# Routing stages of a four-layer model: another form of the threshold search and of the one-hot tables

## The chip, the cores and the metric

The kernel runs on one core of one Trainium2 chip. The metric is the device time of one execution in microseconds (us). A core has TensorE (PE, matrix products), VectorE (DVE), ScalarE (ACT), GpSimd (POOL), SyncE (SP, which here only issues transfers) and 16 DMA engines. Each engine follows its own instruction list, and the lists meet only at semaphores, which a program raises and waits for by hand here.

## The reference

4096 tokens of 256 numbers go through normalisation and these layers, each added to its input: a switch layer (each token to one of 8 experts), linear attention, the switch layer again, a top-two layer, causal attention, the top-two layer again. The change lies in how switch and top-two layers find which token goes where.

A switch layer takes for each token the expert with the largest softmax probability, and each expert keeps its first 256 tokens:

```
probs = softmax(x @ w_switch + b_switch);  routes = probs.argmax(-1)
pos = (cumsum(one_hot(routes), axis=0) * one_hot(routes)).sum(-1) - 1
keep = pos < 256;  slot = routes * 256 + pos
```

A top-two layer gives each token its two largest probabilities, scaled to a sum of one. Each expert then keeps the 640 tokens whose weight for it is largest (those with equal weight in order of token), runs them through its gated feed-forward net, multiplies by the weight and adds the result to the tokens' sums.

## The kernel before

The layers are stages. A stage is a block in which each engine runs its own list; it ends with a barrier of all engines, so nothing of the next stage starts before the last list of this one is done. Each of the four expert layers is a routing stage (`route_stage`, names `switch_a`, `switch_b`, `top_a`, `top_b` in the trace), then an expert stage, which loads weights and gathers its tokens by the tables that the routing has made.

Tokens lie as 32 tiles (NT) of 128 partitions. A routing stage normalises all tiles, has TensorE turn them and multiply by the router's weights, and turns the logits back, so that each partition has 32 x 8 logits (256 elements). VectorE does the rest nearly alone, and `link` makes each of its operations wait for the one before it: the maxima and one-hot choices, in a top-two stage also the gates.

The threshold search, only in top-two stages (lines 515 to 543 on VectorE, 446 to 452 on TensorE), finds for each of the 8 experts the largest number that at least 640 weights (`wt`) reach, two bits of its binary form in a round, 15 rounds. In a round `cand` gets three candidates per expert, one comparison writes `above` (3 x 256 elements in each partition), TensorE multiplies each third with a matrix of ones, which sums over the partitions, VectorE sums PSUM over the 32 tiles to `counts_of` (3 x 8), keeps the candidates that enough weights reach, and takes their maximum as `cur`. The loop is written as five turns of three rounds.

Behind it weights above the threshold are kept, those equal to it in order of token, and prefix sums give each kept token its slot. A slot number is a partition (`part`) and a column (`col`) of a table of 128 x NS (NS is 16 in a switch stage, 40 in a top-two stage). The table is made by products of one-hot matrices (lines 581 to 594 and 461 to 466): `part_hot` has for each of the KT tiles (32, or 64 in a top-two stage, where a token counts twice) a row mask of 128 x 128, `col_hot` three blocks of NS columns: one that says that the slot is taken (1 for the first choice, 2 for the second), one with the token's lane, one with its tile. TensorE adds up KT products in PSUM; a group of 8 starts when its 8 row masks are there. VectorE then works out `m.fetch`, `m.place` and, in a top-two stage, `m.slot`.

SyncE stores normalised tokens to memory during the stage. The order of all of it is that of the code; no planner moves anything.

## Time and profile before

| | us |
|---|---|
| median of 3 runs (lowest, highest) | 3862.62 (3859.47, 3871.78) |
| the profiled execution | 3866.74 |
| its span | 3865.0 |
| PE busy | 3192.4 (83%) |
| DVE busy | 2590.9 (67%) |
| ACT busy | 2006.4 (52%) |
| POOL busy | 566.8 (15%) |

Durations below come from the profiled execution. Busy time is an average over stages that have different limits, so a share of the whole span says little of a stage. The four routing stages and what follows them must be read in the timeline: a row there is one instruction or several of one kind in a row, and the text in brackets says how long its engine was idle before it and on whom it waited.

### The profile page before, as it was taken

The page shows a single profiled execution, that of the slowest core. Times are in us where ns is not written, and L with a number is a line of the kernel's source. Part 1 is how long each engine was busy: PE and PEld are TensorE (multiplying, and loading weights), DVE is VectorE, ACT ScalarE, POOL GpSimd, SP SyncE. Part 2 cuts the span into 40 slices and gives each one's busy share as a digit, 9 for nine tenths or more (in the row PEclk, how much of TensorE's full clock was granted, in tenths as well). Part 3 has the DMA queues.
Part 4 walks back from the last instruction along what each step waited for, and adds up shares of the span by engine and source line. Part 5 has one row for each costly group of instructions (what it writes and reads, how often), then busy time and mean ns, then how long its engine had stood idle before and what let it go on. Part 6 is the DMA issues. An engine that isn't in the chain of part 4 may idle for free. (4 is left out here: it accounts for less than half of the span.)

```text
span 3865.0 us, 79949 instructions
## 1 busy us (share of the span) xinstructions
PE 3192.4 (83%) x29468; PEld 2073.3 (54%) x29468; DVE 2590.9 (67%) x4095; ACT 2006.4 (52%) x4175; POOL 566.8 (15%) x589
## 2 busy tenths in 40 slices
PE   3957799639239996779999999999999999727998
PEld 3832688529129996424444444444444444407998
DVE  5666345667666564399878887898787774375654
ACT  3726344227114442208776777677776667504443
POOL 0310011303024331300000000000000000004442
PEclk7979799859559998959999999999898899858999
DMA  6424887254323332520000000000000000204342
GB/s 215 144 65 127 90 84 81 23 172 144 131 71 98 103 88 58 192 60 10 10 19 26 18 10 19 20 19 16 11 18 10 6 10 2 88 0 133 93 102 44
DMA packets 219629, 254.64 MB, mean 66 GB/s; under 512 B 21857, under 2 KB 181601, under 8 KB 219105
## 3 DMA queue, kind: packets, MB, share of 16 engines
q1 hardware_dynamic: 198368, 221.50, 22.0%
q0 software_dynamic: 20992, 29.42, 3.7%
q8 instruction: 186, 3.05, 0.3%
q14 instruction: 83, 0.67, 0.1%
HBM read 171.86 MB, written 78.97 MB: 65 GB/s over the span
## 5 line engine op out<-in xcount | busy, mean ns | idle before, releaser
L1839 DVE TENSOR_REDUCE attn_pmax<-attn_psS 128x2 f32<-128x1024 f32 (+3 forms) x1152 | 1289.1, 1135 | 228.5 <-PE attn_psS L1733 131.1
L1817 ACT ACTIVATE attn_prob<-attn_psS 128x512 f32<-128x512 f32 (+3 forms) x2304 | 1166.7, 562 | 510.6 <-PE attn_psS L1752 385.1
L1777 PE MATMUL attn_psO<-attn_prob,causal_values 128*17 128x256 f32 (+2 forms) x8464 | 688.4, 398 | 15.5 <-ACT attn_oT L1823 15.5
L1727 PE MATMUL attn_psS<-causal_K,causal_Q 50*128 50x512 f32 (+3 forms) x2304 | 588.7, 506 | 60.6 <-DVE attn_pmax L1839 47.0
L1752 PE MATMUL attn_psS<-causal_Q,causal_K 50*128 50x512 f32 (+3 forms) x2304 | 514.2, 437 | 20.2 <-ACT attn_prob L1817 18.2
L1727 PEld LDWEIGHTS attn_psS<-causal_K,causal_Q 50*128 50x128 f32 x2304 | 233.6, 195 | 523.0 <-issue 337.9
L1752 PEld LDWEIGHTS attn_psS<-causal_Q,causal_K 50*128 50x128 f32 x2304 | 246.4, 192 | 108.2 <-ACT attn_prob L1817 59.9
L1693 POOL MEMSET causal_Q<- 2x1024 f32 x64 | 60.5, 945 | 1521.9 <-PE attn_psS L1758 1477.4
L1777 PEld LDWEIGHTS attn_psO<-attn_prob,causal_values 128*17 128x17 f32 x8464 | 142.4, 96 | 262.4 <-issue 132.8
L2234 DVE TENSOR_TENSOR favor_a<-favor_psA,favor_mask 128x512 f32<-128x512 f32 x128 | 82.5, 686 | 133.6 <-PE favor_psA L2054 133.6
L667 PE MATMUL top_b_x_psG<-top_b_x_aTp,top_b_x_w1p 128*128 128x320 f32 x768 | 134.6, 311 | 3.0 <-DVE top_b_x_w1p L871 3.0
L667 PE MATMUL top_a_x_psG<-top_a_x_aTp,top_a_x_w1p 128*128 128x320 f32 x768 | 134.4, 311 | 3.1 <-DVE top_a_x_w1p L871 3.1
L667 PE MATMUL top_b_x_psU<-top_b_x_aTp,top_b_x_w1p 128*128 128x320 f32 x768 | 134.2, 310 | 0.0
L667 PE MATMUL top_a_x_psU<-top_a_x_aTp,top_a_x_w1p 128*128 128x320 f32 x768 | 134.0, 310 | 0.0
L833 ACT ACTIVATE top_b_x_sg<-top_b_x_psG 128x320 f32<-128x320 f32 x128 | 56.0, 437 | 145.5 <-PE top_b_x_psU L667 145.2
L905 DVE TENSOR_TENSOR last_x_normed<-top_b_x_sg,top_b_x_psU 128x320 f32<-128x320 f32 x128 | 62.3, 487 | 103.2 <-ACT top_b_x_sg L833 103.2
L833 ACT ACTIVATE top_a_x_sg<-top_a_x_psG 128x320 f32<-128x320 f32 x128 | 55.9, 437 | 145.1 <-PE top_a_x_psU L667 144.7
L905 DVE TENSOR_TENSOR x_normed<-top_a_x_sg,top_a_x_psU 128x320 f32<-128x320 f32 x128 | 62.3, 487 | 102.8 <-ACT top_a_x_sg L833 102.8
L667 PE MATMUL top_b_x_psY<-top_b_x_w2p,top_b_x_hidp 128*128 128x256 f32 x960 | 121.5, 285 | 0.0
L667 PE MATMUL top_a_x_psY<-top_a_x_w2p,top_a_x_hidp 128*128 128x256 f32 x960 | 121.5, 285 | 0.0
L667 PEld LDWEIGHTS top_b_x_psG<-top_b_x_aTp,top_b_x_w1p 128*128 128x128 f32 x768 | 118.8, 190 | 3.4 <-issue 3.4
L667 PEld LDWEIGHTS top_a_x_psG<-top_a_x_aTp,top_a_x_w1p 128*128 128x128 f32 x768 | 118.4, 189 | 3.4 <-issue 3.4
(628 smaller groups left out, 4975.1 us busy)
## 6 DMA issues: line engine op xcount, KB each, us to landing
x_normed<-in_L_ffn_w SPq DMA_DIRECT2D x32, 1024.0 KB, 6.3
qk_pairs<-causal_split_parts SPq DMA_DIRECT2D x32, 512.0 KB, 2.7
tokens<-x_normed SPq DMA_DIRECT2D x12, 1024.0 KB, 6.4
qk_parts<-favor_split_parts SPq DMA_DIRECT2D x32, 384.0 KB, 2.7
favor_qs<-qk_parts SPq DMA_DIRECT2D x96, 128.0 KB
favor_ks<-qk_parts SPq DMA_DIRECT2D x96, 128.0 KB
causal_Q<-qk_pairs SPq DMA_DIRECT2D x192, 64.0 KB, 2.3
causal_K<-qk_pairs SPq DMA_DIRECT2D x192, 64.0 KB, 2.3
```

Source lines behind the costliest of these rows:

```text
L667: last = nc.tensor.matmul(out, parts_l[k][sl], parts_r[k][sr], start=(first and k == 0 and i == 0), stop=(final and k == n - 1 and i == 2))
L833: nc.scalar.activation(sg[:, j % 2, :], psG[:, j % 2, 0:W], ACT.Silu).then_inc(s.gated, 1)
L905: nc.vector.tensor_tensor(prod[:, j % PR, :], sg[:, j % 2, :], psU[:, j % 2, 0:W], ALU.mult).then_inc(s.done, 1)
L1693: pool.memset(Q[n % QR][64 * b + MAX_ROW:64 * b + MAX_ROW + 2].bitcast(F32), 0.0)\
L1727: mm = nc.tensor.matmul(psS[:, banks[b], 0:w], Q[n % QR][stack, p, qt * P:(qt + 1) * P], K[stack, ring, p, 0:w], start=True, stop=c < i, s ...
L1752: mm = nc.tensor.matmul(psS[:, banks[b], q0:QB], K[stack, ring, p, k0:k0 + P], Q[n % QR][stack, p, q0:QB], start=True, stop=not diagonal, ...
L1777: mm = nc.tensor.matmul(psO[32 * h:32 * h + DH + 1, q0:q1], V[:, kt, g * G + h, :], prob[:, prob_unit(n, kt) % PR, h, q0:q1], start=first, ...
L1817: nc.scalar.activation(prob[:, k % PR, 2 * p + b, q0:QB], psS[:, banks_of[ev][b], q0:QB], ACT.Exp, scale=DH ** -0.5).then_inc(s.st_done, 1)
L1839: nc.vector.tensor_reduce(pmax[:, n % 2, qt * G + 2 * p:qt * G + 2 * p + 2, c], psS[:, banks_of[ev][0]:banks_of[ev][0] + 2, 0:w], AX.X, AL ...
L2234: nc.vector.tensor_tensor(a[:, 8 * half + b:8 * half + 8:2, :], psA[:, b], bc(mask[:].unsqueeze(1), [P, 4, P]), ALU.mult)\
```

## The change

The search turns `wt` once by two TensorE transposes into `wt_rows`, where a partition holds weights of one expert only: partition p has expert p mod 8 and 256 tokens. A candidate is then one number per partition. Three scalar comparisons of 256 elements, each with its sum as a second output, replace the wide comparison; one matmul of 3 columns with `same_expert` (1 where two partitions have the same expert) replaces the three with ones and the reduction behind them. When the loop is done, the 8 thresholds are turned into a row again.

In all four stages `col_hot` gets two blocks in place of three: lane, and tile number plus one, where the second choice's tiles go on from 33 to 64, so that this one number says taken, tile and choice. ScalarE makes the lane block from `in_col`, while VectorE makes the tile block. Row masks are made by one scalar operation per tile with bf16 lane numbers, in place of one operation for 8 tiles. Two more small operations take the number apart at the end.

```diff
+            wt_rows = sb("wt_rows", [P, NT * E])
+            apart = sb("apart", [P, P], I32)
+            same_expert = sb("same_expert", [P, P], BF16)
...
+                if top2:
+                    pool.iota(apart[:], pattern=[[1, P]], base=P, channel_multiplier=-1).then_inc(s.apart_made, 1)
...
+                act.wait_ge(s.table_made, 3)
+                act.wait_ge(s.cols_made, 1)
+                nc.scalar.activation(col_hot[:, :, 0, :], in_col[:], ACT.Copy, scale=lane[:]).then_inc(s.lane_hot, 1)
...
                 if top2:
+                    pe.wait_ge(s.wt_made, 1)
+                    rows = wt[:].rearrange("p t e -> p (t e)")
+                    for h in range(2):
+                        last = nc.tensor.transpose(psW[:, h * P:(h + 1) * P], rows[:, h * P:(h + 1) * P], m.ident[:])
+                    last.then_inc(s.wt_turned, 1)
                     with pe.Fori(0, ROUNDS // 3) as turn3:
                         for i in range(3):
-                            pe.wait_ge(s.asked_bit, turn3 * 3 + (i + 1))
-                            for k in range(3):
-                                last = nc.tensor.matmul(psB[:, k, :], m.ones[:], above[:, k], start=True, stop=True)
-                            last.then_inc(s.counted_bit, 1)
-                    pe.wait_ge(s.asked_bit, ROUNDS + 1)
+                            pe.wait_ge(s.asked_bit, turn3 * 9 + (3 * i + 3))
+                            nc.tensor.matmul(psB, same_expert[:], counts_of[:], start=True, stop=True)\
+                                .then_inc(s.counted_bit, 1)
+                    pe.wait_ge(s.row_made, 1)
+                    nc.tensor.transpose(psE, found_at[:], m.ident[0:E, 0:E]).then_inc(s.row_turned, 1)
...
+                    if c == 0:
+                        pe.wait_ge(s.tile_hot, 1)
+                        pe.wait_ge(s.lane_hot, 1)
...
+                if top2:
+                    dve.wait_ge(s.apart_made, 1)
+                    link(nc.vector.tensor_scalar(apart[:], apart[:], E - 1, None, ALU.bitwise_and))
+                    link(nc.vector.tensor_scalar(same_expert[:], apart[:], 0.0, None, ALU.is_equal))
                 dve.wait_ge(s.made, 3)
+                dve.wait_ge(s.table_made, 3)
+                link(nc.vector.tensor_copy(lanes_b[:], lanes[:]))
                 dve.wait_ge(s.turned_back, 1)
...
+                    dve.wait_ge(s.wt_turned, 1)
+                    link(nc.vector.tensor_copy(wt_rows[:], psW))
                     with dve.Fori(0, ROUNDS // 3) as turn3:
                         for i in range(3):
                             step = turn3 * (3 * turn) + i * turn
-                            nc.vector.tensor_tensor(cand[:].bitcast(U32), bc(cur[:].bitcast(U32), four),
-                                                    bc(m.bits[:], four), ALU.bitwise_or).then_inc(s.bit_step, 1)
+                            nc.vector.tensor_tensor(cand[:].bitcast(U32), bc(cur[:].bitcast(U32), [P, 4]), bits,
+                                                    ALU.bitwise_or).then_inc(s.bit_step, 1)
                             dve.wait_ge(s.bit_step, step + 1)
-                            nc.vector.tensor_tensor(above[:], bc(wt[:].unsqueeze(1), each), bc(cand[:, 1:4, :].unsqueeze(2), each),
-                                                    ALU.is_ge).then_inc(s.asked_bit, 1)
+                            for k in range(3):
+                                nc.vector.tensor_scalar(above[:, k, :], wt_rows[:], cand[:, k + 1:k + 2], 0.0, ALU.is_ge, ALU.add,
+                                                        accum_out=counts_of[:, k:k + 1]).then_inc(s.asked_bit, 1)
...
-                            nc.vector.tensor_reduce(counts_of[:], psB.rearrange("p k (t e) -> p k e t", e=E), AX.X,
-                                                    ALU.add).then_inc(s.bit_step, 1)
...
+                    nc.vector.tensor_copy(found_at[:], bc(cur[0:E], [E, P])).then_inc(s.row_made, 1)
+                    dve.wait_ge(s.row_turned, 1)
+                    link(nc.vector.tensor_copy(found_row[:, 0, :], psE))
...
-                link(nc.vector.tensor_scalar(col_hot[:, :, 1, :], col_hot[:, :, 0, :], lane[:], None, ALU.mult))
-                link(nc.vector.tensor_tensor(col_hot[:, :, 2, :], col_hot[:, :, 0, :],
-                                             bc(tile_of[:].unsqueeze(2), hots_of), ALU.mult))
-                if top2:
-                    link(nc.vector.tensor_scalar(col_hot[:, NT:, 0, :], col_hot[:, NT:, 0, :], 2.0, None, ALU.mult))
+                nc.vector.tensor_tensor(in_col[:], bc(lanes[:, 0:NS].unsqueeze(1), hots_of),
+                                        bc(col[:].unsqueeze(2), hots_of), ALU.is_equal).then_inc(s.cols_made, 1)
+                dve.wait_ge(s.cols_made, 1)
+                nc.vector.tensor_tensor(col_hot[:, :, 1, :], in_col[:], bc(tile_of[:].unsqueeze(2), hots_of), ALU.mult)\
+                    .then_inc(s.tile_hot, 1)
                 for c in range(0, KT, FETCH):
-                    nc.vector.tensor_tensor(part_hot[:, c:c + FETCH, :], bc(lanes[:].unsqueeze(1), [P, FETCH, P]),
-                                            bc(part[:, c:c + FETCH].unsqueeze(2), [P, FETCH, P]), ALU.is_equal)\
-                        .then_inc(s.hot, 1)
+                    for j in range(c, c + FETCH):
+                        last = nc.vector.tensor_scalar(part_hot[:, j, :], lanes_b[:], part[:, j:j + 1], None, ALU.is_equal)
+                    last.then_inc(s.hot, 1)
```

VectorE, one round inside the search of the first top-two stage, before. A row is a line, an operation, what it writes and reads, and the output's shape:

```order
L525 TENSOR_TENSOR top_a_cand<-top_a_cur,bits 128x32
L527 REGISTER_ALU
L528 TENSOR_TENSOR top_a_above<-top_a_wt,top_a_cand 128x768
L530 TENSOR_SCALAR bits<-bits 128x4
L532 REGISTER_ALU
L533 TENSOR_REDUCE top_a_counts_of<-top_a_psT 128x24
L535 REGISTER_ALU
L536 SCALAR_TENSOR_TENSOR top_a_cand<-top_a_counts_of,top_a_cand 128x24
L539 REGISTER_ALU
L540 TENSOR_REDUCE top_a_cur<-top_a_cand 128x8
```

And the same place now, with `same_expert` and the matmul of 3 columns on TensorE between lines 559 and 563:

```order
L553 TENSOR_TENSOR top_a_cand<-top_a_cur,bits 128x4
L555 REGISTER_ALU
L557 TENSOR_SCALAR top_a_above,top_a_counts_of<-top_a_wt_rows,top_a_cand 128x256 x3
L559 TENSOR_SCALAR bits<-bits 128x4
L561 REGISTER_ALU
L562 REGISTER_ALU
L563 SCALAR_TENSOR_TENSOR top_a_cand<-top_a_psT,top_a_cand 128x3
L566 REGISTER_ALU
L567 TENSOR_REDUCE top_a_cur<-top_a_cand 128x1
L568 REGISTER_ALU
```

The wide comparison has become three (x3), the reduction of PSUM is gone from between the matmul and the product, and every operation but the comparisons has 4 elements or fewer.

VectorE, the tail of the same stage, from the columns' one-hot block on, before:

```order
L582 TENSOR_TENSOR top_a_col_hot<-top_a_lanes,top_a_col 128x64x40
L584 TENSOR_SCALAR top_a_col_hot<-top_a_col_hot,top_a_lane 128x64x40
L585 TENSOR_TENSOR top_a_col_hot<-top_a_col_hot,top_a_tile_of 128x64x40
L588 TENSOR_SCALAR top_a_col_hot<-top_a_col_hot 128x32x40
L590 TENSOR_TENSOR top_a_part_hot<-top_a_lanes,top_a_part 128x1024 x8
L594 COPY top_a_found<-top_a_psT 128x120
L595 SCALAR_TENSOR_TENSOR top_a_token<-top_a_found 128x40
L597 CAST top_a_fetch<-top_a_token 128x40
L599 TENSOR_SCALAR top_a_goes<-top_a_found 128x40
L600 SCALAR_TENSOR_TENSOR top_a_choice<-top_a_goes,top_a_token 128x40
L602 TENSOR_SCALAR top_a_goes<-top_a_found 128x40
```

And now:

```order
L611 TENSOR_TENSOR top_a_in_col<-top_a_lanes,top_a_col 128x2560
L614 TENSOR_TENSOR top_a_col_hot<-top_a_in_col,top_a_tile_of 128x64x40
L618 TENSOR_SCALAR top_a_part_hot<-top_a_lanes_b,top_a_part 128x128 x64
L621 COPY top_a_found<-top_a_psT 128x80
L622 TENSOR_SCALAR top_a_choice<-top_a_found 128x40
L623 SCALAR_TENSOR_TENSOR top_a_goes<-top_a_choice,top_a_found 128x40
L625 TENSOR_SCALAR top_a_goes<-top_a_goes 128x40
L626 SCALAR_TENSOR_TENSOR top_a_token<-top_a_goes,top_a_found 128x40
L628 CAST top_a_fetch<-top_a_token 128x40
L630 SCALAR_TENSOR_TENSOR top_a_choice<-top_a_choice,top_a_token 128x40
L632 TENSOR_SCALAR top_a_goes<-top_a_found 128x40
L633 TENSOR_TENSOR top_a_place<-top_a_choice,top_a_goes 128x40
```

Two operations on the column blocks are gone, eight row mask operations have become 64 smaller ones, and `choice` and two forms of `goes` are worked out ahead of `token` and the table `fetch`.

## Rows read from the trace of the kernel before

**Rows 1.** The page's first line.
```profile
span 3865.0 us, 79949 instructions
```

**Rows 2.** Windows: length, busy time per engine, granted TensorE clock, DMA share, GB/s.
```profile
1033.00:1089.00 56.00, 12.33 (x45) 4.23 (x45) 39.32 (x96) 0.00 (x0) 0.00 (x0) 0.50 0.00 0
1089.00:1127.00 38.00, 9.88 (x70) 6.35 (x70) 30.98 (x57) 0.26 (x1) 0.00 (x0) 0.50 0.01 2
3391.00:3446.00 55.00, 12.32 (x45) 4.24 (x45) 38.71 (x91) 0.00 (x0) 0.00 (x0) 0.50 0.00 0
55.00:61.00 6.00, 2.01 (x32) 1.48 (x32) 5.23 (x10) 0.00 (x0) 0.00 (x0) 0.50 0.00 0
```

**Rows 3.** Timeline, first top-two search: start, duration, engine, line, operation.
```profile
1037.28 0.19 DVE L525 TENSOR_TENSOR top_a_cand<-top_a_cur,bits 128x32 uint32<-128x32 uint32 x1
1037.50 0.96 DVE L528 TENSOR_TENSOR top_a_above<-top_a_wt,top_a_cand 128x768 bf16<-128x768 f32 x1
1038.38 0.16 DVE L530 TENSOR_SCALAR bits<-bits 128x4 uint32<-128x4 uint32 x1
1038.52 0.82 PE L451 MATMUL top_a_psT<-top_a_above,ones_bf 128*128 128x256 bf16 x3 [2.73 <-DVE top_a_above L528]
1039.38 0.96 DVE L533 TENSOR_REDUCE top_a_counts_of<-top_a_psT 128x24 f32<-128x768 f32 x1 [0.83 <-PE top_a_psT L451]
1040.37 0.18 DVE L536 SCALAR_TENSOR_TENSOR top_a_cand<-top_a_counts_of,top_a_cand 128x24 f32<-128x24 f32 x1
1040.59 0.21 DVE L540 TENSOR_REDUCE top_a_cur<-top_a_cand 128x8 f32<-128x32 f32 x1
1040.83 0.19 DVE L525 TENSOR_TENSOR top_a_cand<-top_a_cur,bits 128x32 uint32<-128x32 uint32 x1
```

**Rows 4.** Timeline, before and behind the same loop, and one transpose.
```profile
1033.09 0.43 DVE L519 MEMSET bits<- 128x1 uint32 x4
1033.73 0.19 DVE L525 TENSOR_TENSOR top_a_cand<-top_a_cur,bits 128x32 uint32<-128x32 uint32 x1 [0.20 <-DVE bits L519]
...
1088.58 0.42 DVE L544 TENSOR_TENSOR top_a_keep<-top_a_wt,top_a_cur 128x256 f32<-128x256 f32 x1 [0.21 <-DVE top_a_cur L540]
...
1104.42 0.42 PE L458 MATMUL top_a_psC<-ident,top_a_gates 128*64 128x128 f32 x1 [7.82 <-DVEq L575]
```

**Rows 5.** Timeline, tail of the first top-two stage, VectorE.
```profile
1105.37 2.83 DVE L582 TENSOR_TENSOR top_a_col_hot<-top_a_lanes,top_a_col 128x2560 bf16<-128x2560 f32 x1
1108.23 0.89 DVE L584 TENSOR_SCALAR top_a_col_hot<-top_a_col_hot,top_a_lane 128x2560 bf16<-128x2560 bf16 x1
...
1112.01 0.49 DVE L588 TENSOR_SCALAR top_a_col_hot<-top_a_col_hot 128x1280 bf16<-128x1280 bf16 x1
1112.54 9.17 DVE L590 TENSOR_TENSOR top_a_part_hot<-top_a_lanes,top_a_part 128x1024 bf16<-128x1024 f32 x8
...
1122.79 0.28 DVE L594 COPY top_a_found<-top_a_psT 128x120 f32<-128x120 f32 x1 [1.07 <-PE top_a_psT L465]
```

**Rows 6.** Timeline, tail of the first switch stage, VectorE.
```profile
53.43 0.35 DVE L584 TENSOR_SCALAR switch_a_col_hot<-switch_a_col_hot,switch_a_lane 128x512 bf16<-128x512 bf16 x1
...
54.55 4.63 DVE L590 TENSOR_TENSOR switch_a_part_hot<-switch_a_lanes,switch_a_part 128x1024 bf16<-128x1024 f32 x4
...
59.78 0.21 DVE L594 COPY switch_a_found<-switch_a_psT 128x48 f32<-128x48 f32 x1 [0.60 <-PE switch_a_psT L465]
```

**Rows 7.** One tile's instructions: line, form, ns least/median/most, first and last start.
```profile
L465 PE MATMUL switch_a_psT<-switch_a_col_hot,switch_a_part_hot x32: 214/215/223, 55.8 to 59.5; 128*128 128x48 bf16 x32
```

**Rows 8.** The same for line 180; and the scan, from the timeline.
```profile
L180 DVE TENSOR_SCALAR x_normed<-x_stream,top_a_mean,top_a_rstd x32: 397/405/412, 1004.8 to 1014.8; 128x256 f32<-128x256 f32 x32
...
1092.40 0.69 DVE L371 TENSOR_TENSOR_SCAN top_a_lg<-top_a_restart,top_a_scanned 128x256 f32<-128x256 f32 x1
```

**Rows 9.** Timeline, ScalarE, in the first top-two stage.
```profile
1020.13 0.27 ACT L191 COPY top_a_turned<-top_a_psR 128x128 f32<-128x128 f32 x1 [0.44 <-PE top_a_psR L221]
...
1022.57 0.42 ACT L426 ACTIVATE top_a_ex<-top_a_ex 128x256 f32<-128x256 f32 x1 [0.88 <-DVE top_a_ex L481]
```

More of the change, by code:

```diff
@@ L333, in route_stage @@
         col_u, col = sb("col_u", [P, KT], U32), sb("col", [P, KT])
-        lane, lanes = sb("lane", [P, 1]), sb("lanes", [P, P])
+        lane, lanes, lanes_b = sb("lane", [P, 1]), sb("lanes", [P, P]), sb("lanes_b", [P, P], BF16)
         tile_of = sb("tile_of", [P, KT])
         part_hot = sb("part_hot", [P, KT, P], BF16)
-        col_hot = sb("col_hot", [P, KT, 3, NS], BF16)
-        found = sb("found", [P, 3, NS])
+        col_hot = sb("col_hot", [P, KT, 2, NS], BF16)
+        in_col = sb("in_col", [P, KT, NS], BF16)
+        found = sb("found", [P, 2, NS])
         token, goes = sb("token", [P, NS]), sb("goes", [P, NS])
@@ L514, in _ @@
                                                         op0=ALU.add, op1=ALU.add))
+                    nc.vector.nop().then_inc(s.wt_made, 1)
                     link(nc.vector.memset(cur[:], 0.0))
@@ L519, in _ @@
                         link(nc.vector.memset(m.bits[:, k, :], float(k << 28)))
-                    four = [P, 4, E]
-                    each = [P, 3, NT, E]
+                    bits = m.bits[:].rearrange("p k o -> p (k o)")
+                    dve.wait_ge(s.wt_turned, 1)
+                    link(nc.vector.tensor_copy(wt_rows[:], psW))
                     with dve.Fori(0, ROUNDS // 3) as turn3:
@@ L593, in _ @@
                 dve.wait_ge(s.hot, KT // FETCH + 1)
                 link(nc.vector.tensor_copy(found[:], psF))
-                link(nc.vector.scalar_tensor_tensor(out=token[:], in0=found[:, 2, :], scalar=float(P),
-                                                    in1=found[:, 1, :], op0=ALU.mult, op1=ALU.add))
+                link(nc.vector.tensor_scalar(choice[:], found[:, 1, :], float(NT), None, ALU.is_gt))
+                link(nc.vector.scalar_tensor_tensor(out=goes[:], in0=choice[:], scalar=-float(NT), in1=found[:, 1, :],
+                                                    op0=ALU.mult, op1=ALU.add))
@@ L597, in _ @@
+                link(nc.vector.tensor_scalar(goes[:], goes[:], -1.0, 0.0, ALU.add, ALU.max))
+                link(nc.vector.scalar_tensor_tensor(out=token[:], in0=goes[:], scalar=float(P),
+                                                    in1=found[:, 0, :], op0=ALU.mult, op1=ALU.add))
                 link(nc.vector.tensor_copy(m.fetch[:], token[:]))
-                link(nc.vector.tensor_scalar(goes[:], found[:, 0, :], -1.0, 0.0, ALU.add, ALU.max))
-                link(nc.vector.scalar_tensor_tensor(out=choice[:], in0=goes[:], scalar=float(T), in1=token[:],
+                link(nc.vector.scalar_tensor_tensor(out=choice[:], in0=choice[:], scalar=float(T), in1=token[:],
```

34 lines of the change are left out of this document (17 added, 17 removed).

## The prediction

> **What bounds the kernel now.** I read the page first: one core, a span of 3865.0 us [rows 1]. Then the windows by stage. The change touches only the four routing stages, two of the one-expert kind and two of the top-two kind, and of these a search loop and a tail. In both, the windows show a machine that does one thing at a time: in the search of the first top-two stage TensorE is busy for 12.33 of 56 us, ScalarE and GpSimd for nothing, the DMA share is 0.00, and VectorE has 39.32 us; the second search reads alike, and so do the tails [rows 2]. No store is still running at the end of a stage. What stands on this chain is on the end of the kernel, one for one: the stage closes with a barrier, and only then do weights and tokens of the experts start to load.
>
> Then the timeline of one round of the search [rows 3]. VectorE makes candidates (0.19), compares 768 elements (0.96), TensorE sums them over the partitions in three matmuls (0.82 from first start to last end), VectorE reduces 768 elements of PSUM (0.96), takes the product (0.18) and the maximum (0.21), and the next candidate starts 3.55 us after the last. The gaps are 0.03 to 0.05 us. The shift of the bit table lies under the matmuls. Each stage has 15 rounds; from the first candidate to the instruction behind the loop it is 54.85 us [rows 4], which is 15 x 3.55 and 0.36 us at each of four loop turns. The second stage has the same loop.
>
> **Costs read off the rows.** VectorE at one element per cycle: 2560 elements take 2.83 us, 768 take 0.96 [rows 3, 5]; so 1.04 ns for an element and 0.16 us around them. At four per cycle, bf16 in and out: 512 elements 0.35 and 2560 elements 0.89 [rows 5, 6], so 0.26 ns for an element and 0.22 us around them with a scalar read per partition; the 1280 elements of the next operation, whose scalar is a constant, take 0.49, which leaves 0.16. A per-partition scalar thus costs 0.06 us. Without a wait between them, eight comparisons of 1024 elements start every (9.17 - 1.22) / 7 = 1.136 us, 0.07 more than their elements.
>
> **The search, per round.** The matmuls now have 3 columns in place of 256. Of the 0.39 us of one short matmul the columns are most of the part above about 0.18 (in the switch stage 48 columns take 0.215) [rows 7]; I take 0.18, so 0.64 us go. The reduction of 768 elements goes whole, 0.96 and its gap. The three small operations shrink to 0.163, 0.161 and 0.177. All that is not counting is then 0.163 + 0.03 + 0.05 + 0.18 + 0.04 + 0.161 + 0.035 + 0.177 + 0.035 = 0.87 us.
>
> The comparison becomes three, each over 256 elements, with a per-partition scalar and a sum as second output. No row shows an operation with such a sum. Elements at one per cycle 0.267, 0.07 between starts, 0.06 for the scalar: 0.395 each, and 0.09 until the last has ended, 1.28 for three. Something must also bring the sum out; I take 0.07 each, the gap between starts seen in rows 5, together 1.49 us. The lower end is two elements per cycle and a free sum: 3 x 0.262 + 0.09 = 0.88. The upper end is two cycles for each element, as the only running sum in the trace has it (256 elements in 0.69 [rows 8]), with every sum waiting for the operation before it: 3 x (0.75 + 0.16) = 2.73. I choose 1.49, since plain reductions and comparisons both stand at one per cycle in rows 3.
>
> By the Trainium skill (VectorE: DVE Perf Modes, section "Two Vector instructions with no wait between them") an operation that also writes its accumulator is two instructions, and SBUF — State Buffer, in its rules on the shared port pair, leaves that form out of the modes that use both ports. No run here shows either yet. By them the lower end is out, and the sum stays as chosen.
>
> The round becomes 0.87 + 1.49 = 2.36 in place of 3.55: 1.19 less, 17.9 for 15 rounds, 35.7 for both stages.
>
> **Around the search.** Added ahead of it: two transposes of 128 x 128 on TensorE, which start beside the five memsets (0.6 us) and end with them (one transpose is 0.42 [rows 4]), and the copy of 256 elements out of PSUM, 0.42 and a gap, less the 0.20 that the first candidate waited anyway: +0.3. Behind it: a copy of 8 x 128 (0.19), a transpose of 8 columns (0.25), a copy back (0.17) and four gaps: +0.8. Together +1.1 per stage. The bf16 copy of the lane numbers and the two operations that make the same-expert matrix stand where VectorE waits for the logits, and are hidden.
>
> **The tail of a top-two stage.** Gone: the multiplication by the lane, 0.89, and the doubling, 0.49, each with a gap: -1.46. The lane product goes to ScalarE, beside the tile product of 2.82. ScalarE takes 0.27 for 128 elements and 0.42 for 256 [rows 9], so 1.2 ns for an element, at most 3.1 us for 2560. Its cover is 2.82 plus the first eight row masks, 1.3: nothing is late; without this cover it would be 3.1 per stage.
>
> The 64 row masks were eight operations; now they are 64 of 128 bf16 elements: 0.033 for the elements, 0.07 between starts, 0.06 for the scalar, 0.16 each. Of the scalar's price between unwaited operations the only row is the normalising one: 32 with two such scalars, 404 ns each, their starts 10.0 us apart in all, 0.323 each [rows 8]. That is two elements per cycle and both scalars paid (0.133 + 0.07 + 0.12), or one per cycle and scalars free (0.267 + 0.06). The 404 ns speak for the first (0.133 + 0.16 + 0.12 = 0.41, against 0.427 to 0.55 for the second). So 64 x 0.16 = 10.2, the last end 0.09, and TensorE's last group with 80 columns for 120, 0.83 in place of the 1.08 between the last mask and the copy: 11.15 in place of 10.25 (from 1112.54 to 1122.79 [rows 5]): +0.9. The other end is 0.094 each: -3.3. The Trainium skill (VectorE: DVE Perf Modes, section "The TRN2 errata") gives 58 cycles and the elements by their rate, with no price for such a scalar. By it a mask costs 0.094 and the kernel would win 12.6 us more, which is that other end. The rows of this case stand against it here only by the one duration.
>
> Behind the masks there are two more small operations: +0.4. The sum per top-two stage: -17.9 + 1.1 - 1.46 + 0.9 + 0.4 = -17.0.
>
> **A switch stage.** -0.39 for the lane product, +0.41 for two small operations, 32 masks at 0.16 with the shorter last group 5.78 in place of 5.23 [rows 6]: +0.55. Together +0.57, or -1.6 at 0.094 a mask.
>
> **Sum.** 2 x (-17.0) + 2 x 0.6 = -32.8 us. The profiled execution took 3866.74, 4.1 above the median of 3862.62; its 3834 answers to a median of 3830.
>
> **Rivals.** What is not the counting adds 3 us to the kernel; so with C for a round's counting the change is 30 x (0.87 + C - 3.55) + 3.
> - Counting at two per cycle, its sum free: C = 0.88, -51 us, 3812; with masks at 0.094 even 3799. For it: a scalar operation in f32 seems to run at two per cycle (the 404 ns). Against it: a sum is a chain over the elements, and the reductions run at one.
> - Each sum waits until its comparison has left the pipe, and is itself a full small operation: C = 3 x (0.485 + 0.16) = 1.94, -19 us, 3843. For it: small linked operations all take 0.16 or more in these rows. Against it: unwaited operations overlap.
> - The sum runs at two cycles per element, its read-out overlapped: C = 2.28, -9 us, 3853. The scan's row speaks for it; a scan depends on two operations per element, and a sum on one.
> - Slower: both of these at once. C = 2.73, so the round is 3.60, and the change is +4.5 us, 3867. It turns at C = 2.58, 0.86 us for one count. It must reach 1.0 us to be slower by more than 0.3%. Nothing but the scan's row speaks for it.
>
> **Chances.** Forecast (C from 1.25 to 1.75) 0.58, cheap counting 0.14, waiting sums 0.18, two cycles 0.07, slower 0.03. A measurement here tells about 0.3% from no change, 11.6 us. The first three lie beyond it (0.90); the fourth and half of the last within (0.08); the rest slower (0.02). The range goes from 3806 (cheap counting, partly with cheap masks) to 3848 (waiting sums, dear masks, and a few us of spread between runs).
>
> **What would show it.** In the changed profile: a round 2.36 us from candidate to candidate; three counts 1.49 from first start to last end; the matmul with 3 columns 0.18; the masks 0.16 apart; the search 37 us in place of 54.85; ScalarE's lane product over before the first matmul of the tail. I am wrong if the counts stand 0.6 us apart or more, if the masks stand 0.1 apart, or if the experts' stages change their length, since the sum takes these as untouched.

## The result, and the profile after

| | before | after |
|---|---|---|
| median of 20 executions each | 3855.03 us | 3832.42 us |
| lowest and highest | 3830.28, 3885.82 | 3805.84, 3867.44 |
| profiled execution, its span | 3866.74, 3865.0 | 3805.84, 3804.1 |
| mean granted clock of TensorE in it | 0.886 | 0.897 |

The ratio of the times is 0.9936, with a 95% interval from 0.9911 to 0.9961: the kernel is faster by 0.4 to 0.9%. The ratios here leave out executions more than 1.5% above the fastest of the same kernel, while the medians and the fit below hold all of them. The forecast was 3830. That it stands within 3 us of the median says little, since the lowest and the highest execution of one kernel lie 1.5% apart. The four routing stages say more, since their searches and tails stand at a granted clock of 0.50 before ([rows 2]) and after. First the top of the page of the changed kernel, then the first search in its timeline, from the transposes ahead of it, through the second round, to the instruction behind the loop (columns as in [rows 3]):

```profile
span 3804.1 us, 80199 instructions
PE 3143.0 (83%) x29414; PEld 2057.8 (54%) x29414; DVE 2573.2 (68%) x4399; ACT 2013.4 (53%) x4179; POOL 566.0 (15%) x591
PEclk7979799859659998959999999999999989858999
...
1033.92 0.69 PE L461 MATMUL top_a_psT<-ident,top_a_wt 128*128 128x128 f32 x2 [11.91 <-DVEq L543]
...
1034.11 0.44 DVE L546 MEMSET bits<- 128x1 uint32 x4
1034.72 0.42 DVE L549 COPY top_a_wt_rows<-top_a_psT 128x256 f32<-128x256 f32 x1 [0.17 <-PE top_a_psT L461]
1035.34 0.16 DVE L553 TENSOR_TENSOR top_a_cand<-top_a_cur,bits 128x4 uint32<-128x4 uint32 x1 [0.20 <-DVE top_a_wt_rows L549]
...
1037.59 0.16 DVE L553 TENSOR_TENSOR top_a_cand<-top_a_cur,bits 128x4 uint32<-128x4 uint32 x1
1037.79 0.48 DVE L557 TENSOR_SCALAR_CACHE_REDUCE top_a_above<-top_a_wt_rows,top_a_cand 128x256 bf16<-128x256 f32 x1
1038.19 0.09 DVE L557 DVE_READ_ACCUMULATOR top_a_above<-top_a_wt_rows,top_a_cand 128x1 bf16 x1
1038.19 0.48 DVE L557 TENSOR_SCALAR_CACHE_REDUCE top_a_above<-top_a_wt_rows,top_a_cand 128x256 bf16<-128x256 f32 x1
...
1038.99 0.09 DVE L557 DVE_READ_ACCUMULATOR top_a_above<-top_a_wt_rows,top_a_cand 128x1 bf16 x1
...
1039.14 0.18 PE L466 MATMUL top_a_psT<-top_a_counts_of,top_a_same_expert 128*128 128x3 bf16 x1 [2.06 <-DVE top_a_above L557]
1039.45 0.16 DVE L563 SCALAR_TENSOR_TENSOR top_a_cand<-top_a_psT,top_a_cand 128x3 f32<-128x3 f32 x1 [0.29 <-PE top_a_psT L466]
...
1039.83 0.16 DVE L553 TENSOR_TENSOR top_a_cand<-top_a_cur,bits 128x4 uint32<-128x4 uint32 x1
...
1070.61 0.21 DVE L569 COPY top_a_found_at<-top_a_cur 8x128 f32<-8x128 f32 x1 [0.21 <-DVE top_a_cur L567]
...
1071.39 0.43 DVE L573 TENSOR_TENSOR top_a_keep<-top_a_wt,top_a_found_row 128x256 f32<-128x256 f32 x1
```

A round takes 1039.83 - 1037.59 = 2.24 us, where [rows 3] have 3.55. Each counting comparison lasts 0.48, but the next starts 0.40 behind it, and the read-out of its sum (0.09) starts together with the next comparison, so it costs no time of its own. From the first candidate to the instruction behind the loop it is 35.27 us instead of 54.85 [rows 4].

The tail of the same stage, one tile's operations and then the timeline around them:

```profile
1088.18 2.83 DVE L611 TENSOR_TENSOR top_a_in_col<-top_a_lanes,top_a_col 128x2560 bf16<-128x2560 f32 x1
...
1091.10 2.43 ACT L440 ACTIVATE top_a_col_hot<-top_a_in_col,top_a_lane 128x2560 bf16<-128x2560 bf16 x1 [3.16 <-DVE top_a_in_col L611]
...
L618 DVE TENSOR_SCALAR top_a_part_hot<-top_a_lanes_b,top_a_part x64: 247/250/251, 1093.8 to 1104.0; 128x128 bf16<-128x128 bf16 x64
...
1105.08 0.24 DVE L621 COPY top_a_found<-top_a_psT 128x80 f32<-128x80 f32 x1 [0.81 <-PE top_a_psT L485]
...
1107.17 0.20 DVE L635 TENSOR_TENSOR top_a_slot<-top_a_token,top_a_goes 128x40 uint32<-128x40 f32 x1
1110.26 0.39 SPq L725 DMA_DIRECT2D x_normed<-in_L_ffn_wg  x1
```

ScalarE has made the lane product by 1093.53, before the first mask of 1093.79: hidden. The 64 masks start (1104.0 - 1093.8) / 63 = 0.162 apart. From the first column comparison to the copy it is 16.90 us, against 1122.79 - 1105.37 = 17.42 in [rows 5].

Stage by stage, from the first statistic of the normalisation to the first weight load of the experts, in the two profiled executions (us; the first piece of a stage alone moves by 1 either way between profiles):

| | switch a | switch b | top-two a | top-two b | sum |
|---|---|---|---|---|---|
| before | 54.59 | 53.26 | 136.12 | 137.06 | 381.03 |
| after | 54.43 | 54.01 | 118.46 | 119.96 | 346.86 |

The routing lost 34.2 us where 32.8 were forecast. Counted only behind that first piece (in a top-two stage from the last operation on `wt`, in a switch stage from the first column comparison), the changes are +0.9, +0.9, -17.8 and -17.1, together -33.1. But the two profiled executions are 60.9 apart. Almost all of the other 27 is in the attention, whose code is the same. Two windows of the same work, from its first score matmul to its last, in the kernel before and then in the kernel after (columns as in [rows 2]):

```profile
1641.90:3330.00 1688.10, 1604.20 (x15396) 699.75 (x15396) 1340.17 (x1363) 1182.87 (x2357) 53.45 (x57) 0.93 0.06 16
```

```profile
1625.70:3286.60 1660.90, 1577.24 (x15396) 692.68 (x15396) 1339.31 (x1363) 1183.16 (x2357) 53.43 (x57) 0.95 0.06 17
```

The same 15396 matmuls, and VectorE and ScalarE as busy as before, but the granted clock was 0.95 and not 0.93, and the stretch took 27.2 us less. None of this is work that the change touches, and the experiments had to show whether the clock comes with the change.

### The profile page after: what moved, and what is told of

It reads as the page before. It is cut to its first block and busy times, and to the rows that moved or that the text cites. A ratio compares the mean times of both kernels' runs of the same rounds, so it can differ in the third digit from the quotient of the medians.

```text
span 3804.1 us, 80199 instructions
## 1 busy us (share of the span) xinstructions
PE 3143.0 (83%) x29414; PEld 2057.8 (54%) x29414; DVE 2573.2 (68%) x4399; ACT 2013.4 (53%) x4179; POOL 566.0 (15%) x591
## 5 line engine op out<-in xcount | busy, mean ns | idle before, releaser
L1807 PE MATMUL attn_psO<-attn_prob,causal_values 128*17 128x256 f32 (+2 forms) x8464 | 676.2, 392 | 15.4 <-ACT attn_oT L1853 15.3
L1757 PE MATMUL attn_psS<-causal_K,causal_Q 50*128 50x512 f32 (+3 forms) x2304 | 582.6, 500 | 60.9 <-DVE attn_pmax L1869 47.2
L1782 PE MATMUL attn_psS<-causal_Q,causal_K 50*128 50x512 f32 (+3 forms) x2304 | 508.5, 432 | 19.7 <-ACT attn_prob L1847 17.9
```

The source lines that it names most:

```text
L1757: mm = nc.tensor.matmul(psS[:, banks[b], 0:w], Q[n % QR][stack, p, qt * P:(qt + 1) * P], K[stack, ring, p, 0:w], start=True, stop=c < i, s ...
L1782: mm = nc.tensor.matmul(psS[:, banks[b], q0:QB], K[stack, ring, p, k0:k0 + P], Q[n % QR][stack, p, q0:QB], start=True, stop=not diagonal, ...
L1807: mm = nc.tensor.matmul(psO[32 * h:32 * h + DH + 1, q0:q1], V[:, kt, g * G + h, :], prob[:, prob_unit(n, kt) % PR, h, q0:q1], start=first, ...
```

## The experiments

A median here mixes two things, so each kernel gets two readings beside it: the sum of its four stages in the table's manner, and its time at equal clock. For the second I fitted one line through all 155 executions of the table below, each execution's time against its mean granted clock, with one slope and one level for each kernel (e5 and e7 have one execution each and are not in it). The slope is -3.2 us for 0.001 of clock, and what it leaves over has a standard deviation of 2.5 us; the numbers behind ± are 95% intervals. The searches run at 0.50 [rows 2], so taking L us out of them also raises the mean clock, by L x (0.889 - 0.50) / 3840; at equal clock a kernel then shows only L x (1 - 0.33) = 0.67 L.

| kernel | executions | mean clock | median us | four stages against before | the same behind the first piece | at equal clock against before |
|---|---|---|---|---|---|---|
| before | 65 | 0.8897 | 3848.5 to 3855.0 | 0 | 0 | 0 |
| after | 20 | 0.8888 | 3832.42 | -34.2 | -33.1 | -23.6 ± 1.2 |
| e1 search only | 8 | 0.8906 | 3822.56 | -35.8 | -34.8 | -26.4 ± 1.8 |
| e2 tail only | 10 | 0.8868 | 3863.09 | +1.3 | +1.3 | +1.7 ± 1.7 |
| e3 wait order | 10 | 0.8886 | 3828.48 | -36.1 | -35.9 | -24.7 ± 1.7 |
| e4 wide masks | 10 | 0.8865 | 3840.45 | -36.5 | -36.9 | -27.8 ± 1.7 |
| e6 more semaphores | 12 | 0.8832 | 3873.20 | +7.1 | +6.8 | +2.3 ± 1.6 |
| e8 before again | 12 | 0.8932 | 3843.86 | -0.2 | -0.1 | +1.6 ± 1.6 |
| e9 all together | 8 | 0.8905 | 3818.66 | -40.0 | -40.4 | -28.9 ± 1.8 |

For the change this gives L = 23.6 / 0.67 = 35 us, beside the 34.2 of the stages. It doesn't agree as well everywhere: for e4 it gives 41 beside 36.5, and for e6 3 beside 7.1. So the fit can tell a gain of 30 us from none, and the timelines must tell a few us.

**The search alone (e1).** The kernel before, with the search of after and its own tail.

```diff
...
-                            nc.vector.tensor_tensor(above[:], bc(wt[:].unsqueeze(1), each), bc(cand[:, 1:4, :].unsqueeze(2), each),
-                                                    ALU.is_ge).then_inc(s.asked_bit, 1)
+                            for k in range(3):
+                                nc.vector.tensor_scalar(above[:, k, :], wt_rows[:], cand[:, k + 1:k + 2], 0.0, ALU.is_ge, ALU.add,
+                                                        accum_out=counts_of[:, k:k + 1]).then_inc(s.asked_bit, 1)
...
```

> The new search with the old tail (three column blocks, eight-tile row masks, no ScalarE lane product). Theory, that the search carries the whole gain: from the first statistic to the first weight load a top-two stage is 17.9 us shorter than before (search 54.85 to 35.3, turning +0.7, threshold row +0.8, five more semaphores to clear +0.28), a switch stage 0.3 longer, the kernel 35 us shorter than before at the same TensorE clock. Rival, that part of the 61 us between the two profiled executions comes from the change outside the routing stages: the attention between them is shorter here than in a run of the kernel before with the same granted clock there. Rival two, that search and tail do not add: the top-two stage is shorter by under 16 us.

Measured: median 3822.56, ratio 0.9944 [0.9910, 0.9978]; the stages lost 35.8 us. The first rival, that the change itself shortens the attention, finds no support. The window from its first score matmul to its last is 1675.5 us here, at a clock of 0.93. The program of before has 1688.1 at 0.93 and, in its profile of e8, 1671.8 at 0.94, while e4, which has the new search as well, has 1696.0 at 0.92. Kernels with the change so lie on both sides of before. Rival two falls as well: behind the first pieces the search alone gives -34.8, the tail alone +1.3, and both together -33.1.

**The tail alone (e2).** The kernel before, with the column blocks, masks and last operations of after.

```diff
...
+                for c in range(0, KT, FETCH):
+                    for j in range(c, c + FETCH):
+                        last = nc.vector.tensor_scalar(part_hot[:, j, :], lanes_b[:], part[:, j:j + 1], None, ALU.is_equal)
+                    last.then_inc(s.hot, 1)
...
```

> The new tail in all four routing stages with the old search. Theory: a top-two stage keeps its length (-0.5 from column blocks to the copy of the result, +0.4 for two small operations, +0.17 for three semaphores), a switch stage is 0.6 longer; together +1 to +1.5 us, which no timing tells from nothing. Rival, that the bf16 row masks gain: a top-two stage 2 us shorter or more.

Measured: median 3863.09, ratio 1.0020 [0.9985, 1.0054]; the stages gained 1.3 us. The masks took 10.48, as in after. So the search carries the whole gain, and the tail on its own costs 1.3 us in the stages, which the ratio can't tell from nothing.

**The order of two waits (e3).** In after the product waits for the count of TensorE and then for the step of the bit table. Both targets depend on the turn of the loop. Here the two waits change places.

```diff
-                            dve.wait_ge(s.counted_bit, turn3 * 3 + (i + 1))
                             dve.wait_ge(s.bit_step, step + 2)
+                            dve.wait_ge(s.counted_bit, turn3 * 3 + (i + 1))
```

> The changed kernel with two waits of VectorE in a round of the search exchanged: the one for its own bit shift first, the one for TensorE's count second. Theory, that the register arithmetic for the second wait stands behind the first and so behind the matmul: the gap from the end of the 3-column matmul to the product falls from 0.12 us to 0.04, a round from 2.245 to 2.17, a search by 1.2 us. Rival, that the gap is the time in which a result in PSUM becomes readable after so short a matmul, or a price of the modelled end of the matmul: it stays 0.12.

Measured: median 3828.48, ratio 0.9940 [0.9905, 0.9975]. The medians can't tell 2.7 us; the timeline of a round can:

```profile
1043.02 0.16 DVE L553 TENSOR_TENSOR top_a_cand<-top_a_cur,bits 128x4 uint32<-128x4 uint32 x1
...
1044.57 0.18 PE L466 MATMUL top_a_psT<-top_a_counts_of,top_a_same_expert 128*128 128x3 bf16 x1 [1.97 <-DVE top_a_above L557]
1044.79 0.16 DVE L563 SCALAR_TENSOR_TENSOR top_a_cand<-top_a_psT,top_a_cand 128x3 f32<-128x3 f32 x1 [0.20 <-PE top_a_psT L466]
...
1045.18 0.16 DVE L553 TENSOR_TENSOR top_a_cand<-top_a_cur,bits 128x4 uint32<-128x4 uint32 x1
```

The gap between matmul and product is 0.04 instead of 0.13, and the round 2.16 instead of 2.24. The register operation for the second target is in the traces, in after and then here:

```profile
L562 DVEq ALU_OP  x1: 40/40/40, 1039.4 to 1039.4; - x1
L562 DVEq ALU_OP  x1: 40/40/40, 1044.6 to 1044.6; - x1
```

In after it runs behind the end of the matmul (1039.32), here ahead of it (1044.75). The second target was being worked out after the first, long wait had ended; in front of the long wait it costs nothing.

**Wide masks under the new blocks (e4).** After, with the eight mask operations of before in place of the 64.

```diff
-                        last = nc.vector.tensor_scalar(part_hot[:, j, :], lanes_b[:], part[:, j:j + 1], None, ALU.is_equal)
+                    nc.vector.tensor_tensor(part_hot[:, c:c + FETCH, :], bc(lanes[:].unsqueeze(1), [P, FETCH, P]),
+                                            bc(part[:, c:c + FETCH].unsqueeze(2), [P, FETCH, P]), ALU.is_equal)\
```

> The changed kernel with the row masks made as before, eight tiles in one f32 operation. Theory, that a per-partition scalar is paid in full between unwaited operations (0.06 us of the 0.162 from mask to mask): from the first mask to the copy of the result 10.0 us in a top-two stage in place of 11.29, in a switch stage 5.1 in place of 5.78; the kernel 4 us shorter than the changed one. Rival, that the old masks lose as much to TensorE as they win on VectorE: the copy starts within 0.3 us of where it does in the changed kernel.

Measured: median 3840.45, ratio 0.9947 [0.9909, 0.9984]. From its timeline:

```profile
1095.86 9.16 DVE L617 TENSOR_TENSOR top_a_part_hot<-top_a_lanes,top_a_part 128x1024 bf16<-128x1024 f32 x8
1105.83 0.24 DVE L621 COPY top_a_found<-top_a_psT 128x80 f32<-128x80 f32 x1 [0.81 <-PE top_a_psT L485]
```

First mask to copy is 9.97 us, against 1105.08 - 1093.79 = 11.29 in after. The small masks cost 1.3 us in each top-two stage, and 5.77 - 5.11 = 0.66 in each switch stage. Behind the first pieces the stages are 3.8 us shorter than in after, where 4 were expected; that the median is higher than that of after goes with the lower mean clock.

**Wide masks in bf16 throughout (e5).** The same with both operands in bf16.

```diff
+                    nc.vector.tensor_tensor(part_hot[:, c:c + FETCH, :], bc(lanes_b[:].unsqueeze(1), [P, FETCH, P]),
+                                            bc(part_b[:, c:c + FETCH].unsqueeze(2), [P, FETCH, P]), ALU.is_equal)\
```

> The changed kernel with eight tiles' row masks in one operation as in the kernel before, but with bf16 lane numbers and bf16 slot partitions. Theory, that a comparison of two tensors whose second is one number repeated along the row stays at one element per cycle: 1.14 us from start to start as before with f32. Rival, that two bf16 tensors run at two per cycle: 0.60 us, and a top-two stage is 5 us shorter than with wide f32 masks.

```profile
1095.19 9.16 DVE L617 TENSOR_TENSOR top_a_part_hot<-top_a_lanes_b,top_a_part_b 128x1024 bf16<-128x1024 bf16 x8
```

The same 9.16 us as with f32: an operand that repeats one element along the row did not run faster for being bf16. Behind the first pieces each stage is that of e4 within 0.03 us, so the rival's 5 us didn't come. One execution, 3824.29 us.

**More semaphores (e6).** The kernel before with 24 semaphores that nobody uses, in each routing stage.

```diff
-counted_bit bit_step hot table_made stored w_padded
+counted_bit bit_step hot table_made spare0 spare1 ... spare23 stored w_padded
```

> The kernel before with 24 unused semaphores more in each of the four routing stages, which SyncE clears at the stage's end. Theory, that a semaphore costs 0.055 us there, as the 8 of the change seem to: from VectorE's last operation to the first weight load 2.45 + 1.3 = 3.75 us in a top-two stage, the kernel 5 us longer at the same clock. Rival, that the 0.44 us of the change come from something else at the end of the stage: 2.45 as before. Its computation is that of the kernel before, so its runs also show how the granted clock of one computation is spread beside those of the kernel before: if the lower mean clock of the changed kernel's runs is luck or a matter of how a program lies in memory, this kernel's mean clock can differ from 0.890 as much; if it comes with the shorter routing stages, it stays at 0.890 within 0.002.

Measured: median 3873.20, ratio 1.0053 [1.0026, 1.0081]. From its timeline, the last operation of the stage and the first load behind it:

```profile
1124.40 0.20 DVE L605 TENSOR_TENSOR top_a_slot<-top_a_token,top_a_goes 128x40 uint32<-128x40 f32 x1
1128.83 0.38 SPq L695 DMA_DIRECT2D x_normed<-in_L_ffn_wg  x1
```

4.23 us lie between them, where before has 2.45 and after, with eight more semaphores, 2.89. The code of a stage ends with one clearing instruction on SyncE for each semaphore. At the end of this stage in before, in after and here:

```profile
L46 SPq EVENT_SEMAPHORE_RANGE_CLEAR  x32: 25/25/25, 1125.1 to 1126.8; - x32
L46 SPq EVENT_SEMAPHORE_RANGE_CLEAR  x40: 25/25/25, 1107.8 to 1110.0; - x40
L46 SPq EVENT_SEMAPHORE_RANGE_CLEAR  x56: 25/25/42, 1125.1 to 1128.5; - x56
```

They start 0.055 us apart, and eight of them are the 0.44 us at the end of a stage of after. The end grew by 0.17 us with three more semaphores (e2) and by 0.28 with five (e1, its first three stages), which is 0.055 each again. Of the 24 here the same price makes 1.31, which is what the last stage gained. The other three gained 1.77 to 1.89, because in each of them one clearing starts 0.40 to 0.45 us behind the one before it. The same pause stands in the last stage of after, whose end grew by 0.90 and not 0.44. What causes it stays open. The change in the median, 0.53% or about 20 us, is three times what the stages hold, and the mean clock was the lowest of all: the rest is clock. Stages longer by 7.1 us lower the mean clock by only 0.0007, and it fell by 0.0065 under an unchanged computation, so a lower clock need not come from shorter routing stages.

**Probes (e7).** After, with five groups of eight unwaited operations placed between the copy to `wt_rows` and the loop of each search (two of the groups are shown); they store into a spare tile and the kernel is longer by them.

```diff
+                    for j in range(8):
+                        last = nc.vector.tensor_scalar(probe[:, j, 0:P], lanes_b[:], 5.0, None, ALU.is_equal)
...
+                    for j in range(8):
+                        last = nc.vector.tensor_scalar(probe[:, j, :], wt_rows[:], 0.5, 0.0, ALU.is_ge, ALU.add,
+                                                       accum_out=probe_sum[:, j:j + 1])
```

> The changed kernel with five groups of eight unwaited VectorE operations ahead of each search; only their starts are read. From start to start: row masks of 128 bf16 with a per-partition scalar 0.162 and with a constant 0.10; comparisons of 256 f32 with a per-partition scalar and no sum 0.26, with a constant 0.20 (two elements per cycle); with a constant and a sum 0.34 (one per cycle, scalar's 0.06 gone), its read-out overlapped. Rival for the last: the sum itself costs the time, and the constant changes nothing: 0.40. Rival for the masks: 0.16 is the shortest distance of two operations whatever the scalar.

One line's operations each: 128 bf16 elements with a scalar read per partition, the same with a constant, 256 f32 elements with the one and the other, and 256 with a constant and a sum (columns as in [rows 7]), then the first four groups in the timeline:

```profile
L552 DVE TENSOR_SCALAR top_a_probe<-top_a_lanes_b,top_a_lane x8: 249/249/254, 1037.6 to 1038.7; 128x128 bf16<-128x128 bf16 x8
L555 DVE TENSOR_SCALAR top_a_probe<-top_a_lanes_b x8: 186/188/195, 1039.0 to 1039.7; 128x128 bf16<-128x128 bf16 x8
L558 DVE TENSOR_SCALAR top_a_probe<-top_a_wt_rows,top_a_lane x8: 344/345/352, 1039.9 to 1041.8; 128x256 bf16<-128x256 f32 x8
L561 DVE TENSOR_SCALAR top_a_probe<-top_a_wt_rows x8: 283/284/294, 1042.2 to 1043.6; 128x256 bf16<-128x256 f32 x8
L564 DVE TENSOR_SCALAR_CACHE_REDUCE top_a_probe<-top_a_wt_rows x8: 414/415/420, 1043.9 to 1046.3; 128x256 bf16<-128x256 f32 x8
L564 DVE DVE_READ_ACCUMULATOR top_a_probe<-top_a_wt_rows x8: 85/85/86, 1044.2 to 1046.6; 128x1 bf16 x8
...
1037.56 1.39 DVE L552 TENSOR_SCALAR top_a_probe<-top_a_lanes_b,top_a_lane 128x128 bf16<-128x128 bf16 x8
1038.99 0.91 DVE L555 TENSOR_SCALAR top_a_probe<-top_a_lanes_b 128x128 bf16<-128x128 bf16 x8
1039.93 2.19 DVE L558 TENSOR_SCALAR top_a_probe<-top_a_wt_rows,top_a_lane 128x256 bf16<-128x256 f32 x8
1042.16 1.70 DVE L561 TENSOR_SCALAR top_a_probe<-top_a_wt_rows 128x256 bf16<-128x256 f32 x8
```

From one start to the next, a group's length less its last operation over 7 intervals, (1.39 - 0.249) / 7 = 0.163 for the first group, then 0.103, 0.264, 0.202 and 0.34 us. The scalar read per partition costs 0.06 whether 128 or 256 elements follow, in the duration and in the interval. The sum takes 0.34 - 0.202 = 0.14 us, which is 128 of 256 elements at 1.04 ns: without it the f32 comparison runs at two elements per cycle, with it at one. One execution, 3842.32 us, with the probes in it.

**The kernel before once more (e8).** No edit: the same program, timed in the way of the changed ones.

> The kernel before, unchanged, timed like a changed kernel. Its mean granted clock shows whether the kernels run beside the kernel before get a lower clock whatever they are (so far 0.883 to 0.891, where the kernel before has 0.890): theory, that a second kernel of a call is granted 0.004 to 0.006 less, and its median is 12 to 18 us above that of the kernel before; rival, that the clock belongs to the program and its work, and this one has 0.890 and the same median within 5 us. Either way its time at a given clock is that of the kernel before within 2 us.

Measured: median 3843.86, ratio 0.9978 [0.9950, 1.0007], beside a median of 3848.54 of the executions of before taken with it. Behind the first pieces its stages are those of before within 0.03 us each, and at equal clock it stands within 1.6 us. Yet its mean clock was 0.8932, against 0.8897 for the same program in its other 65 executions with a known clock: 0.0035, or 11 us. So a kernel run second does not as a rule get less clock. That the clock belongs to the program alone is doubtful, but not refuted: the two medians lie within the 5 us that this rival allows, and 0.8932 is above the 0.8899 of those 19 executions of before by about twice the standard error of such a difference.

**All that the runs had pointed to (e9).** After, with the waits exchanged, the wide masks, and five semaphores merged into others.

```diff
-counted_bit bit_step hot table_made apart_made wt_made wt_turned row_made row_turned cols_made tile_hot lane_hot stored
+counted_bit bit_step hot table_made handed turned_over blocks stored
```

> The changed kernel with what the other runs showed put right: the two waits of a round exchanged, the row masks of eight tiles in one f32 operation, no bf16 lane numbers, and five semaphores fewer (the hand-overs between VectorE, TensorE and ScalarE share three). From first statistic to first weight load against the changed kernel: -1.3 (waits), -1.2 (masks), -0.35 (semaphores) in a top-two stage, so 115.6 to 117 us in place of 118.5 and 120.0; -0.6 and -0.35 in a switch stage. Together 7.5 us shorter than the changed kernel at the same clock, some 40 us shorter than the kernel before. Rival, that the masks' gain is lost to waiting for ScalarE's block: the first matmul of the tail starts over 0.1 us behind the first mask operation's end.

Measured: median 3818.66, ratio 0.9926 [0.9890, 0.9962], the lowest median of all, and the best at equal clock: -28.9 against -23.6. Its stages lost 40.0 us. Behind the first pieces they are 7.2 us shorter than those of after, where 7.5 were expected. One thing went against it. In the first search the loop turns are dearer, and the first top-two stage, at 117.6 us, stays above the 115.6 to 117 expected; a turn in its timeline:

```profile
1046.21 0.16 DVE L564 TENSOR_REDUCE top_a_cur<-top_a_cand 128x1 f32<-128x4 f32 x1
1047.26 0.16 DVE L550 TENSOR_TENSOR top_a_cand<-top_a_cur,bits 128x4 uint32<-128x4 uint32 x1 [0.89 <-DVE top_a_cur L564]
```

0.89 us of idle time here and 0.58 to 0.60 at the other three turns, where those of after and of its own second search have 0.38 to 0.41. From the first candidate to the instruction behind the loop the first search took 35.13 us, only 0.14 less than in after, and the second 33.92. In e4 and e5 the turns of the first search are dearer too, 0.47 to 0.51. Nothing was tried on this, and its cause stays open.

## Why the prediction was right, and where it missed

**The bound.** Right: VectorE's chain in the search stood on the path one for one. The stages lost what the chain lost, and the stretches of the experts kept their length (380.3 and 379.9 us in the last one).

**The counting.** Forecast 1.49 us for three, measured 1.29 from the first count's start (1037.79) to the last read-out's end (1039.08). The 0.395 per count was right (0.40). The step that failed is the read-out, priced at 0.07 each: the rows have it as an operation of its own, of 85 ns, that starts with the next count and costs nothing. The Trainium skill (VectorE: DVE Perf Modes, section "Two Vector instructions with no wait between them") has such an operation as two instructions, and the trace agrees: TENSOR_SCALAR_CACHE_REDUCE and DVE_READ_ACCUMULATOR. The Trainium skill (SBUF — State Buffer, section "Who interferes with whom") leaves the form with an accumulator out of the modes that use both ports. The probes agree: 0.34 us with the sum, 0.202 without.

**Two of the rivals** fell on the same rows: counting at two per cycle (0.26 us a count) and waiting sums (0.645); 0.40 was measured. A sum at two cycles per element, whose evidence was the scan of [rows 8], fell too. Its 2.28 us doesn't follow from the prediction's own terms: with the read-out overlapped they give 3 x (0.533 + 0.07 + 0.06) + 0.09 = 2.08, 6 us less for the kernel.

**The round.** Forecast 2.36, measured 2.24. Less 0.20 for the counts, more 0.08 for the gap behind the matmul, which the prediction took as 0.04 from [rows 3]. That gap is the order of the two waits (e3). It was there to be read in the change, where the wait for the bit table stood behind the wait for TensorE; the prediction costed instructions and left out what a wait on a computed number needs. Search by loop: -17.9 forecast, -19.6 measured.

**Around the search.** +0.3 ahead of it became +0.69: the two transposes take 0.69 in a row and end 0.06 behind the memsets, the copy starts 0.11 later, and the 0.20 ahead of the first candidate, which I had subtracted, is still there behind the copy. Behind it +0.8 forecast, 1071.39 - 1070.61 = 0.78 measured.

**The tail.** Lane product hidden: right. Masks 0.16 apart: right (0.162), and the probes show both terms of that price. By the rule of the Trainium skill (VectorE: DVE Perf Modes, section "The TRN2 errata"), 58 cycles and the elements by their rate, a mask is estimated at (58 + 128 / 4) / 0.96 GHz = 0.094 us. With a constant for the scalar the interval was 0.103, with the scalar per partition 0.163. First column comparison to copy: -0.56 forecast, -0.52 measured. Two more small operations: +0.4 forecast, +0.41 measured. Switch stages: +0.57 forecast, their tails +0.45 measured (8.35 to 8.80 us from the first column comparison to the last operation), and +0.9 with the end of the stage.

**A term that wasn't in the sum.** 0.44 us at the end of each stage from the eight new semaphores, as e6 shows, and the pause of the last stage, 2.2 us in all. No step of the prediction looked at what the stage's end does for every semaphore.

**The sum.** A top-two stage: -19.6 + 0.69 + 0.77 - 0.52 + 0.41 + 0.44 = -17.8; forecast -17.0, measured -17.8 behind the first piece. The second one has -17.1: its end is 0.5 dearer by the pause, and the work between search and tail 0.2. The forecast total, -32.8, and the measured one, -33.1 behind the first pieces and -34.2 with them, agree because the misses nearly cancel: 1.7 gained and 0.8 lost in each top-two stage, 0.7 lost besides in the second one, and 0.3 lost in each switch stage.

**The median.** Here the prediction was lucky. It took 0.3% as what a measurement can tell and a few us as the spread; the executions of one kernel spread over 1.5%, and the three times of before that the prediction had lay by chance within 12 us. With the stages shorter by 34.2, the medians moved by 22.6. The mean clock of after was 0.8888 over 20 executions. By the gain alone it should have been 0.8897 + 0.0035 = 0.8932; the missing 0.0044 is 14 us. The interval of the ratio, 15 to 34 us, just holds the 34. Why one set of executions is granted 0.004 less than another stays open: e8 shows the same program with a difference of 0.0035 and e6 the same computation with 0.0065, so it need not come from the change, but it isn't excluded that part of it does. The direction of the verdict doesn't hang on it: after, e1, e3, e4 and e9 all lie 24 to 29 us below before at equal clock, and e2 doesn't.

## What to carry to other kernels

A serial search loop is worth its number of rounds: counting inside the comparison removed the reduction of the matrix of counts, and made the TensorE product three columns wide. Price such a loop by intervals between starts, not by durations, and put the wait that ends last at the end of several waits, since each computed target is worked out only when the wait ahead of it is over. Count a stage's semaphores as well, where they are cleared one by one before the next stage may start. When a small gain must be judged in a kernel whose clock moves, compare the stages themselves, and fit time against the granted clock, before a median is believed.

## What the runs showed of the hardware that I had not expected

- The read-out of an accumulator (85 ns) overlaps the next operation: three counts in a row start 0.40 us apart, though each lasts 0.48.
- A scalar read per partition adds 0.06 us to each operation, in its duration and in its interval, unwaited or not.
- Clearing a semaphore at a stage's end costs 0.055 us, used or not; 24 more lengthen the end by 1.31 to 1.89 us, with a pause of 0.40 to 0.45 in three stages of four whose cause is open.
- The mean granted clock explains nearly all of the spread between executions, 3.2 us for 0.001, and most of the difference between profiles sits in the attention: 1660.8 to 1696.0 us in eleven profiles of the same attention, at 0.95 to 0.92. The row of slices in the profile shows the clock at 0.8 or above in nearly all slices there, and at half in slices of the routing.
- The same program drew a mean clock of 0.8897 in 65 executions and of 0.8932 in 12, and the same computation with 24 unused semaphores 0.8832 in 12.
